# The first expert's weight maxima taken from free attention tiles, its scales and halves made in earlier stages

**Profile.** How to read it: one execution, slowest core, us unless ns; L and a number is a source line. 1 busy time by engine, 2 the same in 40 slices (tenths; PEclk the granted TensorE clock), 3 DMA queues, 4 the chain that set the end, 5 groups by cost and what they waited for, 6 DMA issues and landing times. The chain is left out here.

```text
span 2882.3 us, 48932 instructions
## 1 busy us (share of the span) xinstructions
PE 2675.7 (93%) x19041; PEld 1238.5 (43%) x19041; DVE 2263.8 (79%) x4752; ACT 1591.5 (55%) x2601; POOL 999.9 (35%) x542
## 2 busy tenths in 40 slices
PE   7998999999999987499998789889999999999999
PEld 4665333333333336366666444323333333333327
DVE  7897899999989947778884676688888888788733
ACT  3542466777666775434442554346665666666561
POOL 1000001100110110321201430257877878778781
PEclk9998899999999998699999999799999999999999
DMA  4232221332132103332311467302020220202203
GB/s 136 88 81 78 49 46 28 64 61 53 28 64 57 28 18 114 77 101 81 121 54 37 151 198 204 104 12 60 12 67 13 69 63 12 67 17 66 70 12 125
DMA packets 142327, 200.93 MB, mean 70 GB/s; under 512 B 14432, under 2 KB 109040, under 8 KB 139136
## 3 DMA queue, kind: packets, MB, share of 16 engines
q1 hardware_dynamic: 131680, 173.21, 21.9%
q0 software_dynamic: 9056, 24.59, 4.1%
q10 hardware_dynamic: 1360, 0.01, 0.0%
HBM read 121.21 MB, written 76.02 MB: 68 GB/s over the span
## 5 line engine op out<-in xcount | busy, mean ns | idle before, releaser
L912 POOL TENSOR_TENSOR at_probs<-at_probs 128x2048 f32<-128x2048 f32 (+3 forms) x205 | 726.4, 3546 | 204.7 <-PE at_acc L1092 111.8
L949 ACT ACTIVATE at_probs<-at_st 128x512 f32<-128x512 f32 (+3 forms) x1280 | 580.4, 550 | 384.2 <-PE at_st L1036 240.9
L394 DVE TENSOR_REDUCE at_part<-at_s 128x1 f32<-128x512 f32 (+3 forms) x1280 | 689.9, 603 | 66.1 <-PE at_s L432 30.4
L369 ACT ACTIVATE at_probs<-at_st 128x1024 f32<-128x1024 f32 (+3 forms) x640 | 541.7, 895 | 278.1 <-PE at_st L451 142.6
L970 DVE TENSOR_REDUCE at_part<-at_s 128x1 f32<-128x512 f32 x768 | 500.3, 681 | 101.0 <-PE at_s L1028 97.8
L511 PE MATMUL at_acc<-at_probs,at_v 128*32 128x512 f32 (+3 forms) x2560 | 307.0, 553 | 8.2 <-ACT at_otile L356 7.8
L964 DVE CUSTOM_DVE_ANT_0 at_s<-at_s,at_later 128x384 f32<-128x384 f32 (+3 forms) x512 | 247.5, 498 | 71.8 <-PE at_s L1028 66.7
L1028 PE MATMUL at_s<-all_k,all_q 96*128 96x512 f16 (+3 forms) x640 | 214.1, 363 | 13.2 <-PEq L43 4.9
L1036 PE MATMUL at_st<-all_q,all_k 98*128 98x512 f16 (+3 forms) x640 | 214.5, 361 | 7.2 <-DMA all_q<-at_strip 5.7
L1036 PE MATMUL at_st<-at_qT,at_kT 98*128 98x512 f16 (+3 forms) x640 | 211.1, 351 | 4.2 <-ACT at_probs L949 2.3
L1028 PE MATMUL at_s<-at_kT,at_qT 96*128 96x512 f16 (+3 forms) x640 | 207.6, 352 | 3.2 <-DVE at_part L970 1.6
(11 more groups left out here) (376 smaller groups left out, 3951.4 us busy)
## 6 DMA issues: line engine op xcount, KB each, us to landing
att<-at_otile SPq DMA_DIRECT2D x64, 256.0 KB, 2.1
lin_w_raw<-in_W SPq DMA_DIRECT2D x16, 1024.0 KB, 5.2
at_v<-v SPq DMA_DIRECT2D x11, 1024.0 KB, 11.2
v<-pr_vt SPq DMA_DIRECT2D x32, 256.0 KB
exp_out<-ex_ot SPq DMA_DIRECT2D x32, 256.0 KB, 2.3
v<-p_vt SPq DMA_DIRECT2D x32, 256.0 KB, 4.2
p_xs<-in_x SPq DMA_DIRECT2D x8, 512.0 KB, 5.3
qhi<-p_parts SPq DMA_DIRECT2D x8, 512.0 KB, 3.7
```

Of the source, the lines that this page charges most:

```text
L369: act.activation(probs[:, quad % RING, heads_down * p:heads_down * (p + 1), off:QB], st_ps[n % st_slots][:, :, off:QB], ACT.Exp, scale=EXP ...
L394: dve.tensor_reduce(part[:, w % 2, qt * HG + h, j:j + 1], s_ps[n % S_SLOTS][:, 0:width], AX.X, ALU.max).then_inc(item_free, 1)
L912: pool.tensor_tensor(total, total, probs[:, slots.slot[quad], :, off:QB], ALU.add).then_inc(add_done, 1)
L949: act.activation(probs[:, slots.slot[quad], h, off:QB], st_ps[n % ST_SLOTS][:, off:QB], ACT.Exp, scale=EXP_SCALE).then_inc(exp_done, 1)
```

**Starting point.**

| | before |
|---|---|
| median of three runs | 2880.25 us (2878.69 to 2886.7) |
| the profiled execution, its own time | 2884.07 us |
| its span | 2882.3 us |
| TensorE matmul busy | 2675.7 us, 93% |
| VectorE busy | 2263.8 us, 79% |
| ScalarE busy | 1591.5 us, 55% |
| GpSimd busy | 999.9 us, 35% |
| mean granted TensorE clock | 0.959 |

**Task.**

```python
def block_forward(x, ...):                       # x: 4096 tokens of 256
    ...
    scores = jnp.einsum('bqhd,bkhd->bhqk', q, k) / math.sqrt(hd)
    ...
    attn = jnp.einsum('bhqk,bkhd->bqhd', probs, v).reshape(Bb, Tt, d) @ Wproj
    x = x + attn
    h2 = layernorm(x, ln2_g, ln2_b)
    gates = jax.nn.softmax((flat @ Wgate).astype(jnp.float32), -1).astype(flat.dtype)
    _, top_inds = jax.lax.top_k(gates, TOPK)
    ...
    hmid = jax.nn.gelu(jnp.einsum('ecd,edf->ecf', exp_in, W1) + b1[:, None, :], approximate=False)
    exp_out = jnp.einsum('ecf,efd->ecd', hmid, W2) + b2[:, None, :]
```

**Change tried.** The sync engine, at the end of group 6 of the first attention, loads both weights of the first expert, the b1 biases and the layer-norm vectors into the V, Q and K tiles that group 6 leaves. VectorE finds the maxima at the end of its attention program, GpSimd shares them behind its work there, and VectorE makes bounds and scales at the start of the projection stage. The routing loads the first expert's weights again into their own tiles, and there only the halves are made: the lower ones behind the token indices as before, the upper ones behind the token tiles of ScalarE. The small tensors and semaphores of `Halves` are allocated before the attention, the large ones where they were.

```diff
@@ -231,7 +231,7 @@
 FIRST_LOADS = (12 + HG) * 16
 
 
-def narrow_attention(nc, tag, C, q_hi, q_lo, k_hi, k_lo, v, out, q_first, k_first, first_ld, masks, A, heads, kv_sum, kvd):
+def narrow_attention(nc, tag, C, q_hi, q_lo, k_hi, k_lo, v, out, q_first, k_first, first_ld, masks, A, heads, kv_sum, kvd, X):
     hd = 16
     st_slots, S_SLOTS = 2, 3
     K = 3 * hd
@@ -285,6 +285,10 @@
         block = c.block()
 
         base = narrow_rows
+
+        def early_places(k):
+            return ([V[k][:, :, :].rearrange("p c n -> p (c n)")] +
+                    [t[:, :, :].rearrange("p a n -> p (a n)").bitcast(F32) for t in (QT[k], KT[k])])
 
         def load(eng, g):
             k = g % 2
@@ -323,9 +327,14 @@
                     elif w == 1:
                         load(sp, 1)
                         sp.dma_start(kvd[:, :, :], heads.unsqueeze(1).to_broadcast([P, B * NF, P + 8])).then_inc(heads_ld, 16)
-                elif ev[0] == "EV" and ev[1] == last_unit[ev[1][0]] and ev[1][0] + 2 < GROUPS:
+                elif ev[0] == "EV" and ev[1] == last_unit[ev[1][0]] and ev[1][0] + 2 <= GROUPS:
+                    g = ev[1][0]
                     sp.wait_ge(pv_done, quads_done[ev[1]])
-                    load(sp, ev[1][0] + 2)
+                    if g + 2 < GROUPS:
+                        load(sp, g + 2)
+                    else:
+                        with nc.allow_non_contiguous_dma(reason="a few hundred floats"):
+                            X.look_ahead(sp, early_places(g % 2))
             while ended:
                 store(ended.pop(0)[0])
                 stored_units += 1
@@ -344,6 +353,7 @@
                 A.load(pool, g)
                 A.spread(pool, g)
                 A.scale(pool, g)
+            X.share(pool, 0)
 
         @block.scalar
         def _(act):
@@ -418,6 +428,7 @@
                     dve.wait_ge(strip_ready, t + 1)
                     dve.nop().then_inc(item_free, 1)
                     n += 1
+            X.early_most(dve)
 
         @block.tensor
         def _(pe):
@@ -1892,7 +1903,7 @@
             pool.tensor_tensor(part, part, self.inverse[rows, q * QB:(q + 1) * QB], ALU.mult).then_inc(self.scaled, 1)
 
 
-def project_and_gate(nc, C, w, sides, A, x_all, logits, mean, rstd, shift, std, var, z, z_rows, z_kept, z_ready):
+def project_and_gate(nc, C, w, sides, A, X, x_all, logits, mean, rstd, shift, std, var, z, z_rows, z_kept, z_ready):
     WID = D + E
     XS = 8
     PAIRS = NB // 2
@@ -1971,6 +1982,8 @@
                                                 op0=ALU.mult, op1=ALU.mult))
                 dve.nop().then_inc(root_ready, 1)
 
+            X.bounds(dve)
+            X.scales(dve, 0)
             for m in range(PAIRS):
                 for t in range(8 * m, 8 * m + 8):
                     tile(t)
@@ -2088,7 +2101,6 @@
                 pool.wait_ge(z_kept[k], NB // 4 * 16)
             pool.wait_ge(rows_ready, 1)
             gather_tokens(pool, z_rows, rows_at, xin, rows_ld, 0, 0)
-            X.share(pool, 0)
 
         @block.scalar
         def _(act):
@@ -2186,11 +2198,6 @@
             dve.wait_ge(turned, 1)
             link(ts(found[:, :], rt_ps[:, 0:WIDE], 2048.0, None, ALU.add))
             dve.tensor_copy(rows_at[:, :], found[:, :]).then_inc(rows_ready, 1)
-            X.most_of_others(dve)
-            for n in range(2):
-                X.most_of(dve, 0, n)
-            X.bounds(dve)
-            X.scales(dve, 0)
             for n in range(2):
                 for half in range(2):
                     X.lower(dve, 0, n, half)
@@ -2247,14 +2254,13 @@
 
     def __init__(self, c, W):
         self.W = W
-        self.raw = [c.sb("w1_raw", [P, NF, FF], F32), c.sb("w2_raw", [P, NFF, D], F32)]
-        self.parts = [[c.sb(f"w{n + 1}{k}", [P, 2, *raw.shape[1:]], F16) for n, raw in enumerate(self.raw)] for k in range(2)]
-        self.b1n, self.b2 = c.sb("b1n", [E * NFF, P], F32), c.sb("b2", [P, 2, D], F32)
         self.gb, self.gbx = c.sb("gb2", [P, 2, NF], F32), c.sb("gbx", [P, 2, NF], F32)
         self.most, self.top = c.sb("most", [P, 5], F32), c.sb("top", [P, 5], F32)
         self.bound = c.sb("bound", [P, 4], F32)
         self.limit, self.scale = c.sb("limit", [P, E, 3], F32), c.sb("scale", [P, E, 3], F32)
         self.back = c.sb("back", [P, E, 2], F32)
+        self.early_ld = [c.sem(f"early{n}_ld") for n in range(2)]
+        self.early_small_ld = c.sem("early_small_ld")
         self.raw_ld = [c.sem(f"raw{n}_ld") for n in range(2)]
         self.b2_ld = [c.sem(f"b2_ld{k}") for k in range(2)]
         self.bias_ld, self.maxed, self.shared, self.scaled = (c.sem(n) for n in ("bias_ld", "maxed", "shared", "scaled"))
@@ -2263,6 +2269,39 @@
         self.chain, self.cleared = c.sem("w_chain"), c.sem("w_cleared")
         self.linked = 0
 
+    def open(self, c):
+        self.raw = [c.sb("w1_raw", [P, NF, FF], F32), c.sb("w2_raw", [P, NFF, D], F32)]
+        self.parts = [[c.sb(f"w{n + 1}{k}", [P, 2, *raw.shape[1:]], F16) for n, raw in enumerate(self.raw)] for k in range(2)]
+        self.b1n, self.b2 = c.sb("b1n", [E * NFF, P], F32), c.sb("b2", [P, 2, D], F32)
+
+    def source(self, e, n):
+        return self.W["W1" if n == 0 else "W2"][e].rearrange("(c p) n -> p c n", p=P)
+
+    def look_ahead(self, sp, places):
+
+        first, second, third = places
+        self.early = [first.rearrange("p (c n) -> p c n", c=NF), second.rearrange("p (c n) -> p c n", c=NFF)]
+        self.early_b1 = third[0:E * NFF, 0:P]
+        for n in range(2):
+            sp.dma_start(self.early[n], self.source(0, n)).then_inc(self.early_ld[n], 16)
+        sp.dma_start(self.early_b1, self.W["b1"].rearrange("e (f p) -> (e f) p", p=P)).then_inc(self.early_small_ld, 16)
+        sp.dma_start(self.gb[:, 0, :], self.W["ln2_g"].rearrange("(c p) -> p c", p=P)).then_inc(self.early_small_ld, 16)
+        sp.dma_start(self.gb[:, 1, :], self.W["ln2_b"].rearrange("(c p) -> p c", p=P)).then_inc(self.early_small_ld, 16)
+
+    def early_most(self, dve):
+        dve.memset(self.most[:, 4:5], 0.0).then_inc(self.cleared, 1)
+        dve.wait_ge(self.cleared, 1)
+        for n in range(2):
+            dve.wait_ge(self.early_ld[n], 16)
+            dve.tensor_reduce(self.most[:, n:n + 1], self.early[n], AX.XY, ALU.max,
+                              apply_absolute_value=True).then_inc(self.maxed, 1)
+        dve.wait_ge(self.early_small_ld, 48)
+        for y in range(2):
+            dve.tensor_reduce(self.most[:, 2 + y:3 + y], self.gb[:, y, :], AX.X, ALU.max,
+                              apply_absolute_value=True).then_inc(self.maxed, 1)
+        dve.tensor_reduce(self.most[0:E * NFF, 4:5], self.early_b1, AX.X, ALU.max,
+                          apply_absolute_value=True).then_inc(self.maxed, 1)
+
     def link(self, dve, ins):
         self.linked += 1
         ins.then_inc(self.chain, 1)
@@ -2271,15 +2310,12 @@
     def load(self, sp, e, n):
         if e:
             sp.wait_ge(self.lower_done[n], 2 * e)
-        src = self.W["W1" if n == 0 else "W2"][e].rearrange("(c p) n -> p c n", p=P)
-        sp.dma_start(self.raw[n][:, :, :], src).then_inc(self.raw_ld[n], 16)
+        sp.dma_start(self.raw[n][:, :, :], self.source(e, n)).then_inc(self.raw_ld[n], 16)
 
     def load_first(self, sp):
         for n in range(2):
             self.load(sp, 0, n)
         sp.dma_start(self.b1n[:, :], self.W["b1"].rearrange("e (f p) -> (e f) p", p=P)).then_inc(self.bias_ld, 16)
-        sp.dma_start(self.gb[:, 0, :], self.W["ln2_g"].rearrange("(c p) -> p c", p=P)).then_inc(self.bias_ld, 16)
-        sp.dma_start(self.gb[:, 1, :], self.W["ln2_b"].rearrange("(c p) -> p c", p=P)).then_inc(self.bias_ld, 16)
         for e in range(2):
             self.load_b2(sp, e)
 
@@ -2287,20 +2323,10 @@
         sp.dma_start(self.b2[:, e % 2, :], self.W["b2"][e:e + 1, :].to_broadcast([P, D])).then_inc(self.b2_ld[e % 2], 16)
 
     def most_of(self, dve, e, n):
-        if e and n == 0:
+        if n == 0:
             dve.wait_ge(self.shared, e)
         dve.wait_ge(self.raw_ld[n], 16 * (e + 1))
         dve.tensor_reduce(self.most[:, n:n + 1], self.raw[n][:, :, :], AX.XY, ALU.max,
-                          apply_absolute_value=True).then_inc(self.maxed, 1)
-
-    def most_of_others(self, dve):
-        dve.memset(self.most[:, 4:5], 0.0).then_inc(self.cleared, 1)
-        dve.wait_ge(self.cleared, 1)
-        dve.wait_ge(self.bias_ld, 48)
-        for y in range(2):
-            dve.tensor_reduce(self.most[:, 2 + y:3 + y], self.gb[:, y, :], AX.X, ALU.max,
-                              apply_absolute_value=True).then_inc(self.maxed, 1)
-        dve.tensor_reduce(self.most[0:E * NFF, 4:5], self.b1n[:, :], AX.X, ALU.max,
                           apply_absolute_value=True).then_inc(self.maxed, 1)
 
     def share(self, pool, e):
@@ -2334,6 +2360,8 @@
 
     def upper(self, act, e, n):
         act.wait_ge(self.scaled, e + 1)
+        if e == 0:
+            act.wait_ge(self.raw_ld[n], 16)
```

(9 more changed lines are left out.)

**After the run.** Change in run time: -0.28%.

| | before | after |
|---|---|---|
| median of 20 runs each, same comparison | 2881.93 us (2874.13 to 2890.54) | 2871.53 us (2867.11 to 2880.26) |
| ratio, 95% interval | | 0.9972 (0.9962 to 0.9982) |
| the profiled execution, time / span | 2884.07 / 2882.3 us | 2879.39 / 2877.7 us |

By the ratio the kernel is 0.28% faster, 8.1 us (5.2 to 11.0), where 14 us were forecast. Single runs of one and the same kernel spread over 13 to 16 us, so stretches are compared here inside the traces.

The account below looks back on a forecast made before the run. The end of the routing was held bound by VectorE, GpSimd and ScalarE in turn, with TensorE empty. Taking 14.1 us out of it gave 2880.3 - 14.1 = 2866.2 us; predicted 2866 us, range 2861 to 2872 us.

Parts of the forecast that it names:

- the end of the routing: Before the expert stage: maxima, all-reduce and scales leave the path, so the first tokens' turn starts 14.1 us earlier.
- the gathers that are now last: End of the routing: the token gathers end last, at 1174.6 us, and the last lands at 1176.6 us.
- half a microsecond for gathers slowed by VectorE's lower halves: End of the routing: half a microsecond allowed for slower gathers beside VectorE, so the turn starts near 1177.1 us.
- the turn of the first tokens: TensorE, start of the expert stage: begins near 1177.1 us instead of 1191.2 us; gathers land 3.0 us after issue.
- the experts behind it shift as a whole: Expert stage: all experts move earlier together by the 14.1 us won at the end of the routing.
- the early part: Before the projection's first tile: early maxima and small neighbours need about 5.5 us of VectorE's 43.9 us idle; little cost.
- the scale chain: Projection start: some 2.7 us while the first tile is awaited, perhaps delaying it half a microsecond, absorbed by later waits.
- The forecast way to a slower end: Early loads hold back the last group's strip rows, early all-reduce delays projection scaling: 10 us each, about 2886 us; slower 0.03.

**Why the prediction was half right.**

The direction was right and the size was not: 14.1 us were forecast, the ratio gives 8.1 us (5.2 to 11.0), and the traces account for 8 to 10 us.

The main cause of the gain: the maxima, GpSimd's all-reduce with the load of its configuration, the scales and the upper halves left the end of the routing, where all other engines waited for them. From the token indices to the first matmul of the expert stage it was 22.1 us and is 9.2 us, 12.8 us less. The prediction had this step right and put it at 14.1 us. What it mis-sized is the end, the gathers that are now last. It allowed half a microsecond for gathers slowed by VectorE's lower halves, but the four gathers took 6.0 us instead of 4.9 us (single ones 1.36 and 1.85 us instead of 1.11 and 0.97 us). It let the turn of the first tokens (their transposes on TensorE) begin at the landing, 3.0 us after the last gather's start; it began 3.5 us after it, behind the change of stages and a transpose of the biases. Together that is 1.2 us. The Trainium skill, in "GPSIMD Engine Reference", section "Key points", names contention between GpSimd and VectorE instructions with two SBUF inputs, which the lower halves are; the slow gathers stand in all five traces where these halves run beside them and in none of the three where the maxima do, but no run changed these halves alone, so that they are the cause is not shown.

The step that failed is "the experts behind it shift as a whole": nothing was put down for a loss in the expert stage. From the expert stage's first matmul to the second expert's first matmul it was 54.9 us and is 58.0 to 58.4 us in three traces of the changed kernel. In these traces GpSimd's all-reduce and its tensor operations (additions and multiplications of tiles) take turns at one configuration, which the instruction `MODIFY_POOL_CONFIG` changes. In the kernel before, the all-reduce of the first expert loaded it, 5.5 us on the path, and the seven other experts' all-reduces, with only gathers in between, found it there. The change moved this first all-reduce ahead of the projection stage, whose scaling on GpSimd puts the other configuration back. The load so returned in front of the second expert's all-reduce, 6.2 to 6.4 us, and 3.2 us of it reached VectorE, where 0.5 us was waited before. TensorE's gap in front of the first expert's last product grew from 1.9 us to 4.1 us, its granted clock beside it was 0.57, 0.79 and 0.82 in slices of 8, 8 and 6 us of the three traces instead of 1.00, and its 96 matmuls took 12.7 us and 12.3 us in two of them instead of 10.6 us.

Measured from the first matmul of the first expert's second weight to the second expert, where the load acts, it was 29.9 us and is 34.1 to 34.7 us, so the load costs 4.2 to 4.8 us. That the whole stretch grew by only 3.1 to 3.5 us is scatter in its front: TensorE waited 1.4 us for the first expert's second four gathers in the one trace of the kernel before, 0.5 and 0.8 us in the traces of two variants of it, and 0 to 0.7 us in the three traces of the changed kernel.

Two edits of the changed kernel show that it is this load. With an idle all-reduce, whose result nothing reads, at the start of GpSimd's routing program, where it waits anyway, the stretch of 58.2 us was 54.5 us, with the gap at 1.9 us and the clock full. With the second expert's all-reduce moved ahead of the third expert's gathers, so that the load fell into a wait, it was 53.9 us. From the second weight's first matmul it was 29.9 and 30.1 us. Both leave the 12.8 us of the routing as they are. The Trainium skill, in "GPSIMD Engine Reference", section "Instruction dispatch", says that the first call to freshly loaded code costs about 6 us that no instruction of the profile shows; the 5.5 to 6.5 us here agree.

So the sum is 12.8 us won less 4.2 to 4.8 us lost, 8.0 to 8.6 us where that wait is the same in both kernels, and 9.4 to 9.9 us against the one trace of the kernel before. Both lie in all three intervals measured for the changed kernel (8.1, 9.5 and 10.4 us faster). The times can't tell the repaired kernels from the changed one: by the ratios the idle all-reduce gives 0.9 us and the moved one 5.5 us, with intervals over 6 us wide, where the traces give 3.8 and 4.1 us. That this load takes back part of the gain rests on the traces.

The rest of the prediction: the early part was held to be nearly free. Alone, beside the complete late path, it measured 2.3 us slower (1.4 faster to 5.8 slower), which neither shows a cost nor rules out a small one, but the traces show none. VectorE had room for it, 36.7 us still idle behind it. With the scale chain the first projection tile was added 2.9 us after the first projection matmul, and 2.1 and 1.2 us after it in the two traces without the chain: a delay of 0.7 to 1.6 us, not 0.5 us. The reciprocal of the attention's sums, which the GpSimd scaling waits for, came 5.6 us after that matmul in both kernels. The forecast way to a slower end, strip rows held back by the early loads and a late scaling on GpSimd, didn't come: over the end of the attention, from one and the same matmul, it took 92.4 to 93.9 us in six traces with the early loads and 92.5 and 93.8 us in two without, and counted from the first projection matmul, that scaling began 0.1 to 0.6 us later. The load of the configuration was named by no step of it, as a gain or as a loss, and yet it is 5.8 us of the 12.8 us: with the idle all-reduce alone, and nothing of the change, the kernel before became 6.9 us (3.5 to 10.4) faster.

**What to carry to other kernels.**

An idle time of some 6 us in front of a GpSimd all-reduce that the profile gives to no releaser was a load of its configuration here; look for the configuration instructions of its line, and let a first, idle call take the load where GpSimd waits anyway. Moving a GpSimd operation across one of another kind moves the load too, so follow every later operation of either kind. When work leaves the path, count the room in front of each later operation: here GpSimd had 4.9 us between the last gather and the second expert's maxima, and the load took over 6 us. And compare a stretch over several traces of both kernels before its length is taken for a loss: the front of this one differs by 1.4 us between traces.

**What the runs showed of the hardware.**

- GpSimd's configuration stays over gathers: in the kernel before, one load (1174.8 us) served the all-reduces of eight experts, with sixty gathers between them. In the changed kernel a tensor operation behind an all-reduce changed it back (1091.7 us), and the next all-reduce loaded again.
- From the configuration's change to an all-reduce that waited for nothing else it took 5.5 to 6.5 us, on thirteen loads in eight traces. It runs while GpSimd waits: in the changed kernel's attention 2.2 us of it stood behind the maxima, and in front of the all-reduce that was moved ahead of the gathers none.
- A gap of 4.1 us on TensorE in front of the first expert's last product came with a lower granted clock at its end and behind it in three traces of three; one of 1.8 to 2.1 us at the same place didn't in five of five. The gap of 4.2 us in front of the second expert's last product, which all eight traces have, came with it in all eight.
